# Gates of a mixture of experts: spread over partitions by DMA through DRAM in place of a select matmul

### What does this kernel compute?

```python
logits = jnp.einsum('td,ed->te', x.astype(jnp.float32), gate_w)
probs = jax.nn.softmax(logits, axis=-1)
topk_w, topk_ids = jax.lax.top_k(probs, TOP_K)
topk_w = topk_w / jnp.sum(topk_w, axis=-1, keepdims=True)
gates = jnp.zeros((T, NUM_EXPERTS), jnp.float32).at[jnp.arange(T)[:, None], topk_ids].add(topk_w)
g = jnp.einsum('td,edf->etf', x, w_gate)
u = jnp.einsum('td,edf->etf', x, w_up)
h = jax.nn.silu(g) * u
down = jnp.einsum('etf,efd->etd', h, w_down)
routed = jnp.einsum('te,etd->td', gates, down)
shared = jax.nn.silu(x @ sw_gate) * (x @ sw_up) @ sw_down
out = routed + shared
```

### What does the change do?

The gates stay fp32. Each batch's gates are transposed to 8 rows of `gates_T`; when two batches are there, SP stores them to a DRAM tensor `gates_rows`. For each chunk SP then loads the row of each expert in it back, repeated over that expert's partitions, into one of four slots in `k_rep` (a buffer of the attention stages), up to three chunks ahead. VectorE's second product reads that slot in place of the PSUM bank. The bf16 parts, the select table, what builds it and its matmuls are gone.

```diff
+        gates_rows = nc.dram_tensor("gates_rows", (NX, T), F32, kind="Internal").ap()
...
-        select = sb("select", [P, NX * F], BF16)
...
-        gate1 = sb("gate1", [P, 2, NX])
-        gate_parts = sb("gate_parts", [P, 2, PARTS, NX], BF16)
-        gates_T = sb("gates_T", [P, T], BF16)
+        gates_T = sb("gates_T", [NX, T])
...
+        def spread_of(c):
+            hf, fc = divmod(c, FC)
+            return k_rep[:, 2 * (FCR * hf + fc) % TILES:2 * (FCR * hf + fc) % TILES + 2, :].bitcast(F32)\
+                .rearrange("p t s -> p (t s)")
+        def experts_of(fc):
+            cuts = [P * fc, *(F * e for e in range(NX) if P * fc < F * e < P * fc + P), P * fc + P]
+            return [(a // F, slice(a - P * fc, b - P * fc)) for a, b in zip(cuts, cuts[1:])]
+        SPREAD_OVER = [c for c in range(2 * FC) if c % FC < FCR]
+        spread_at = {}
+        for i, c in enumerate(SPREAD_OVER):
+            at = max(0, SPREAD_OVER[max(0, i - SPREADS + 1)], line.gates_at[2 * (c // FC) + 1] - line.moe0)
+            spread_at.setdefault(at, []).append(c)
...
@@ sync
+                c = s - line.moe0
+                for hf in range(2):
+                    if s == line.gates_at[2 * hf + 1]:
+                        sp.wait_ge(*copied("gates", 2 * hf))
+                        sp.wait_ge(*copied("gates", 2 * hf + 1))
+                        sp.dma_start(gates_rows[:, 512 * hf:512 * hf + 512], gates_T[:, 512 * hf:512 * hf + 512])\
+                          .then_inc(s_rows[hf], 16)
+                for d in spread_at.get(c, []):
+                    hf, fc = divmod(d, FC)
+                    i = SPREAD_OVER.index(d)
+                    sp.wait_ge(s_rows[hf], 16)
+                    if i >= SPREADS:
+                        sp.wait_ge(s_hid, SPREAD_OVER[i - SPREADS] + 1)
+                    for e, rows in experts_of(fc):
+                        n = rows.stop - rows.start
+                        sp.dma_start(spread_of(d)[rows, :],
+                                     gates_rows[e:e + 1, 512 * hf:512 * hf + 512].to_broadcast([n, 512]))\
+                          .then_inc(s_spread[i % SPREADS], 16)
...
@@ gpsimd
-                    link(pool.memset(gates_T[:, :], 0.0))
-                    link(pool.memset(select[:, :], 0.0))
-                    link(pool.memset(select[0:NX, :], 1.0))
...
@@ vector, gates and steps
-                link(dve.tensor_tensor(gate0[:, :, :], chosen[:, :, 0, :], chosen[:, :, 1, :], ALU.add))
...
-                link(dve.tensor_copy(hi, gate0[:, :, :]))
-                link(dve.tensor_tensor(gate1[:, :, :], gate0[:, :, :], hi, ALU.subtract))
-                link(dve.tensor_copy(mi, gate1[:, :, :]))
-                dve.tensor_tensor(lo, gate1[:, :, :], mi, ALU.subtract).then_inc(s_gp, 1)
+                dve.tensor_tensor(gate0[:, :, :], chosen[:, :, 0, :], chosen[:, :, 1, :], ALU.add).then_inc(s_gp, 1)
...
-                        dve.wait_ge(s_e, FCR * (c // FC) + fc + 1)
-                        dve.tensor_tensor(h_, mid[:, :], ps[:, 4, :], ALU.mult).then_inc(s_hid, 1)
+                        dve.wait_ge(*spread_until(c))
+                        dve.tensor_tensor(h_, mid[:, :], spread_of(c), ALU.mult).then_inc(s_hid, 1)
...
@@ tensor
-                    for h in range(2):
-                        last = pe.transpose(area(it, psb)[0:PARTS * NX, P * h:P * h + P],
-                                            gate_parts[:, h, :, :].rearrange("p j e -> p (j e)"), identb[:, :])
+                        last = pe.transpose(dst[0:NX, P * h:P * h + P], gate0[:, h, :], ident[:, :])
...
-                        pe.wait_ge(*copied("gates", 2 * hf + 1))
...
-                    if fc < FCR:
-                        if c >= 1:
-                            pe.wait_ge(s_hid, c)
-                        mm(ps[:, 4, :], select[:, P * fc:P * fc + P], gates_T[:, 512 * hf:512 * hf + 512])\
-                            .then_inc(s_e, 1)
```

More of the change, by code:

```diff
@@ L51 @@
 DOWN_CUT = FC // 2
-PARTS = 3
 SLOT = 32
@@ L67 @@
 NHID = DOWN_LAG + 1
+SPREADS = 4
 MISC = NBANK - 1
@@ L118 @@
 }
-INIT_AT = (1, 0, 2)
+INIT_AT = 1
 FILL = {
@@ L147, in __init__ @@
         self.afterwards = {}
-        for i, s in enumerate(INIT_AT):
-            self.hook(s, "init", i)
+        self.gates_at = {}
+        self.hook(INIT_AT, "init")
         for b in range(1, B):
@@ L166, in __init__ @@
             self.hook(s, "weights", i)
-        self.hook(WEIGHTS_AT[0], "select")
         for unit, at in PAD_AT.items():
@@ L207, in __init__ @@
                 self.add(gates[1], 0, ("gates", b))
+                self.gates_at[b] = gates[1]
             n += PER[a]
@@ L244, in decoder_kernel @@
         ps = stack.enter_context(nc.psum_tensor("ps", [P, NBANK, 512], F32))
-        psb = ps[:, :, :].bitcast(BF16)
+        gates_rows = nc.dram_tensor("gates_rows", (NX, T), F32, kind="Internal").ap()
         res = sb("res", [P, NT, E])
@@ L338, in decoder_kernel @@
         s_heads = sem("head_masks_made")
-        s_sel = sem("select_copied")
+        s_rows = sems("gate_rows_stored", 2)
         s_ident = sem("identity_made")
         s_mask = sem("mask_made")
-        s_const = sem("constants_made")
         s_xn = sem("xn_done")
@@ L364, in decoder_kernel @@
         s_gexp = sem("router_exp")
-        s_gp = sem("gate_parts_done")
+        s_gp = sem("gates_done")
         s_g = sem("gate_proj")
         s_u = sem("up_proj")
-        s_e = sem("gates_spread")
+        s_spread = sems("gates_spread", SPREADS)
         s_silu = sem("silu_done")
@@ L485, in hid_views, with spread_until @@
             return *(h[0:r, n % NHID, :] for h in hid_half), hidden[0:r, n % 2, :]
+        def spread_of(c):
[10 more added lines that the diff above has]
+            spread_at.setdefault(at, []).append(c)
+        def spread_until(c):
+            mine = [x for i, x in enumerate(SPREAD_OVER) if x <= c and (i - SPREAD_OVER.index(c)) % SPREADS == 0]
+            return s_spread[SPREAD_OVER.index(c) % SPREADS], 16 * sum(len(experts_of(x % FC)) for x in mine)
         def splits_x(c):
@@ L546, in _ @@
                 for what, *arg in line.chain.get(s, []):
[L547 to L550, removed]
                     if what == "stack_q":
@@ L610, in _, with init @@
                 pad(0, 0, half)
[L612 to L618, removed]
-                    link(pool.memset(gates_T[:, :], 0.0))
-                    link(pool.memset(select[:, :], 0.0))
-                    link(pool.memset(select[0:NX, :], 1.0))
[L622 to L626, removed]
+            def init():
+                pool.memset(v_s[1][:, :, :], 1.0).then_inc(s_vones, 1)
+                for e in range(NX):
+                    pool.memset(number[:, e:e + 1], float(e))
             for s in range(line.steps):
@@ L741, in copy_item @@
                     b = it[1]
-                    act.wait_ge(s_const, 1)
-                    last = copy(gates_T[0:PARTS * NX, b * S:b * S + S], area(it, psb)[0:PARTS * NX, 0:S])
+                    last = copy(gates_T[:, b * S:b * S + S], src[0:NX, 0:S])
                 last.then_inc(s_item[lane_of[it]], 1)
@@ L881, in gates @@
                                        ALU.mult))
-                link(dve.tensor_tensor(gate0[:, :, :], chosen[:, :, 0, :], chosen[:, :, 1, :], ALU.add))
-                hi, mi, lo = (gate_parts[:, :, j, :] for j in range(PARTS))
                 if i >= 1:
                     dve.wait_ge(*in_psum("gates", GATED[i - 1]))
-                link(dve.tensor_copy(hi, gate0[:, :, :]))
-                link(dve.tensor_tensor(gate1[:, :, :], gate0[:, :, :], hi, ALU.subtract))
-                link(dve.tensor_copy(mi, gate1[:, :, :]))
-                dve.tensor_tensor(lo, gate1[:, :, :], mi, ALU.subtract).then_inc(s_gp, 1)
+                dve.tensor_tensor(gate0[:, :, :], chosen[:, :, 0, :], chosen[:, :, 1, :], ALU.add).then_inc(s_gp, 1)
             def residual(a, b):
@@ L1291, in _ @@
                     pe.wait_ge(s_moe, 16 * (N_WEIGHTS + 1))
-                    pe.wait_ge(s_sel, 16 * (PARTS - 1))
                 if 0 <= c < 2 * FC:
```

### Where does the old version spend its time?

One profiled execution on the slowest core, in us unless ns is written; L12 is line 12 of the kernel. 1 busy time (PEld: TensorE's weight loads), 2 busy tenths in 40 slices (PEclk: granted clock), 3 DMA queues, 4 the chain that ended last, 5 costly groups with the idle time before them and its releaser, 6 DMA issues.

```text
span 398.0 us, 7068 instructions
## 1 busy us (share of the span) xinstructions
PE 367.4 (92%) x2568; PEld 267.6 (67%) x2568; DVE 237.8 (60%) x523; ACT 190.7 (48%) x382; POOL 181.3 (46%) x253
## 2 busy tenths in 40 slices
PE   7789999999989999989779989779999998999995
PEld 7555655566556565567558777567878886888884
DVE  6867565556845794647446865676664574544442
ACT  1212556656635675645214668325455545454441
POOL 3481635564281384456252635613446334445431
PEclk9789999999969999999997999869999999999998
DMA  4517055277205327541540000000000000100001
GB/s 145 190 38 141 4 81 169 85 150 103 77 2 81 59 30 101 62 63 17 85 79 2 4 6 2 2 0 0 3 0 2 0 2 0 55 1 2 0 0 56
DMA packets 9331, 18.88 MB, mean 47 GB/s; under 512 B 1104, under 2 KB 3584, under 8 KB 9296
## 3 DMA queue, kind: packets, MB, share of 16 engines
q1 hardware_dynamic: 8144, 12.37, 18.2%
q10 hardware_dynamic: 1152, 6.05, 4.8%
HBM read 7.50 MB, written 1.05 MB: 21 GB/s over the span
## 4 chain that ended last, share of the span: by engine, by line
PE 61%; DVE 15%; issue 12%; POOL 7%; ACT 3%; DMA 1%; DVEq 0%; POOLq 0%; ACTq 0%
PE ps L1057 36%; PE ps L1063 16%; POOL xn L668 4%; PE ps L1078 3%; DVE neg_row L961 2%; PE ps L1131 2%; DVE neg_row L958 2%; POOL down_half L653 2%; PE ps L1086 2%; POOL up_half L647 1%; DVE newton L227 1%; DVE stats L831 1%; DVE newton L228 1%; DVE low L913 1%; PE ps L1137 1%
## 5 line engine op out<-in xcount | busy, mean ns | idle before, releaser
L637 POOL TENSOR_SCALAR_AFFINE_SELECT probs<-probs 128x512 f32<-128x512 f32 (+1 forms) x112 | 64.3, 587 | 93.8 <-ACT probs L764 75.8
L1063 PE MATMUL ps<-x_half,up_half 128*128 128x512 f32 (+1 forms) x312 | 76.8, 395 | 2.4 <-POOL up_half L647 2.4
L1057 PE MATMUL ps<-q_stack,k_heads 104*128 104x512 f32 (+2 forms) x224 | 69.2, 403 | 0.0
L647 POOL TENSOR_TENSOR up_half<-up_s,up_half 128x512 fp32r<-128x512 f32 (+1 forms) x26 | 32.7, 1257 | 75.1 <-ACT up_half L675 75.1
L1057 PE MATMUL ps<-k_heads,q_stack 96*128 96x512 f32 (+1 forms) x160 | 63.2, 460 | 3.9 <-DVE neg_row L950 1.9
L764 ACT ACTIVATE probs<-ps 128x1024 f32<-128x1024 f32 x48 | 49.1, 1024 | 35.4 <-PE ps L1057 34.9
L1063 PEld LDWEIGHTS ps<-x_half,up_half 128*128 128x128 f32 (+1 forms) x312 | 55.4, 183 | 15.5 <-issue 1.5
L958 DVE TENSOR_REDUCE neg_row<-ps 128x4 f32<-128x1024 f32 x32 | 39.2, 1224 | 30.0 <-PE ps L1057 30.0
L605 POOL TENSOR_SCALAR k_heads<-k_rep,head_mask 104x256 fp32r<-104x256 f32 (+1 forms) x48 | 35.1, 749 | 22.2 <-DVE k_rep L907 19.8
L1063 PE MATMUL ps<-down_half,hid_half 128*128 128x256 f32 (+1 forms) x312 | 44.9, 294 | 0.0
L1057 PE MATMUL ps<-probs,v 128*32 128x256 f32 (+1 forms) x768 | 42.2, 338 | 1.7 <-ACT flat L675 1.0
(11 more groups left out here) (116 smaller groups left out, 526.1 us busy)
## 6 DMA issues: line engine op xcount, KB each, us to landing
q_stack<-high SPq DMA_DIRECT2D x14, 256.0 KB, 5.6
up_s<-in_w_up ACTq DMA_DIRECT2D x4, 792.0 KB, 4.3
k_rep<-high SPq DMA_DIRECT2D x8, 256.0 KB, 5.6
q_stack<-low SPq DMA_DIRECT2D x7, 256.0 KB, 6.0
down<-in_w_down ACTq DMA_DIRECT2D x2, 768.0 KB, 4.8
res<-in_x SPq DMA_DIRECT2D x4, 256.0 KB, 4.2
k_rep<-low SPq DMA_DIRECT2D x4, 256.0 KB, 6.2
out<-res SPq DMA_DIRECT2D x4, 256.0 KB, 2.4
```

The lines of the kernel that those rows point to most:

```text
L637: pool.affine_select(out=blk, in_=blk, compare_op=ALU.is_ge, fill=0.0, base=0, pattern=[[0, 512 // width], [1, P]], channel_multiplier=-1)\
L647: pool.tensor_tensor(lo, w, hi, ALU.subtract).then_inc(s_uplo, 1)
L1057: return pe.matmul(dst, lhsT, rhs, start=start, stop=stop)
L1063: last = pe.matmul(dst, a, b, start=start and k == 0, stop=stop and k == len(todo) - 1, **more)
```

### How fast was the old version?

| | before |
|---|---|
| time, median of 3 runs (us) | 397.24 (396.26 to 398.45) |
| time of the profiled execution (us) | 399.7 |
| its span in the trace (us) | 398.0 |
| TensorE matmul busy (us) | 367.4 (92%) |
| TensorE weight load busy (us) | 267.6 (67%) |
| VectorE, ScalarE, GpSimd busy (us) | 237.8, 190.7, 181.3 |
| MoE steps in the trace (us) | from 268.5 to the end |
| select matmuls | 22, 390 ns each with their fill, first at 271.4 us, last at 380.3 us |

### What was predicted before the run?

TensorE was taken to bound the MoE stage. Savings of 5.1 us (matmuls) and 0.5 us (conversions), in all about 5.5 of 397.2 us, with the DRAM trip hidden, led to 391.9 us expected, between 389.5 and 396.0.

### What happened to the run time?

The kernel now needs 1.1% less time.

| | before | after |
|---|---|---|
| time, median (us) | 397.22 (394.16 to 398.84, 20 runs) | 393.50 (389.52 to 397.32, 20 runs) |
| the same, a second set of runs (us) | 397.01 (17 runs) | 395.12 (12 runs) |
| span of the profiled execution (us) | 398.0; profiled again: 391.3 | 391.3; profiled again: 392.2 |
| its mean granted clock | 0.957; again: 0.986 | 0.981; again: 0.977 |

The ratio after to before is 0.9889 (95% interval 0.9866 to 0.9913) in the first set, and 0.9965 (0.9944 to 0.9987) in the second. The medians take all runs; the ratios leave out those that took over 1.5% longer than the fastest run of the same kernel in its set, 6 of the 20 after the change.

What follows compares the result with a forecast made beforehand.

Steps and rivals of the forecast that it cites:

- 22 matmuls at 0.23 us: MoE stage, both halves: TensorE sets the pace, so taking out all 22 gate-spreading matmuls saves 5.1 us.
- The row that carried the sum: Second-half chain of waits, nothing but TensorE: 24 projection matmuls take 4.17 us, then one gate-spreading matmul adds 0.23 us.
- Taking four conversions per batch away: Four small VectorE conversions per batch go; TensorE stood waiting for them for the last batch, counted as some 0.5 us.
- The trip through DRAM: Gate store plus repeat load, about 5 us: first product just in time, two or three us delay hidden, later loads 13 us ahead.
- 0.4 us of room: MoE chunk: slack between GpSimd's low part landing and TensorE wanting it, 0.63 us before, 0.4 without the select matmul.
- the way to a slower kernel: MoE loop: products delay GpSimd by 0.69 us, stretching chunks 0.06 us; late first gates cost 1 us; 399.6 us, slower chance 0.08.
- The select table built on GpSimd early: Near the kernel's start, beside a stage that TensorE and VectorE set: removing its building was counted as nothing.

### Why was the prediction right in its direction and wrong in its sum?

The forecast was 391.9 us, 5.3 us less than before (its two gains, 5.1 and 0.5 us, add up to 5.6). 393.5 us were measured, and 395.1 us in a second set. The change by itself is worth less: 2.0 us by lines through the spans at equal granted clock, and 2.25 us in the MoE stage of the profiles.

- **TensorE sets the pace in the MoE stage, so 22 matmuls at 0.23 us are worth 5.1 us.** This term held for one half and failed for the other. In the second half of the tokens 65.00 us became 62.63 us, 2.37 us or 0.22 us for each of its eleven matmuls. The first half gained nothing: from its second step on (the clock fell in the first step of two profiles) it took 59.46 us before and 59.79 us after. The row that carried the sum came from the second half and was applied to both. In the first half VectorE also does the norms and gates of the last two batches, and there TensorE waits for the chain VectorE, ScalarE, GpSimd in some steps; with the matmuls alone taken out of the old kernel, that half gained only 0.74 us.
- **Taking four conversions per batch away saves some 0.5 us where TensorE waited for the last batch.** Right in kind, and half the size: that wait went from 0.59 us to 0.35 us. With the matmuls gone and the conversions kept it grew to 1.0 us, so they would have cost more after the change than before.
- **The trip through DRAM is hidden.** Right. The first load was issued 1.9 us after the gate copy began, and with the median of 3.5 us to landing it came 1.1 us before its use; no engine waited for one.
- **VectorE's product from SBUF and GpSimd get in each other's way, with 0.4 us of room.** This was put as the way to a slower kernel, through GpSimd's up subtraction delayed in every chunk by 0.69 us, and the sum has no term for it. That is the step that cost the most. The collision is real, and it is the main reason why the gain was halved, but it works the other way round: mostly the product, begun later, waits for the subtraction (mean 0.92 us against 0.69, 1.54 at worst), and what GpSimd pays, it pays on its other subtraction (mean 1.04 us against 0.74). In the second half both are hidden. In the first, late products hold up ScalarE's cast of the next weights, and TensorE waits. With the product read from PSUM and all else as in the changed kernel, that half took 57.33 us: the collision costs 2.46 us there, as much as the whole change gains. Against the kernel before, that is 2.13 us less, near the 2.3 us that the sum gave to ten matmuls. (The matmuls alone gave 0.74 us; 0.83 us of the difference goes with the wait for the last batch's gates, 0.99 us there and 0.16 us here.)
- **The select table built on GpSimd early counts for nothing.** Right: the old kernel without its select matmuls still builds the table, the changed kernel with its product from PSUM does not, the clock fell alike in their profiles, and the MoE stage began at 265.89 and 265.95 us.

The main cause of the measured outcome is thus 2.37 us of TensorE time in the second half, with nothing from the first, where the collision of VectorE and GpSimd (2.46 us) took back what the matmuls and conversions gave. The medians of the first set stand 3.7 us apart. The rest of that goes, as far as it can be told, with the clock, which the forecast did not weigh (of that set's runs of the kernel before, the clock is known for the profiled one alone): one and the same kernel before had a span of 398.0 us at a mean granted clock of 0.957 and of 391.3 us at 0.986, with the MoE stage beginning 6.7 us apart and lasting equally long. That the first set came so much nearer to the forecast than the change by itself does is luck. What decides where the clock falls in a run was not tried.

### What carries over to other kernels?

Price a removed instruction stage by stage: the same matmul was worth 0.22 us where TensorE ran on end, and 0.07 us (0.74 us for ten, taken out alone) where another chain set some of the steps. Moving an operand of a VectorE operation from PSUM to SBUF is not free when GpSimd works beside it: look at what GpSimd does in the 1.3 us around it, and who waits for both. And where spans of one kernel go with the granted clock, compare stages between two profiles, or runs at equal clock, before explaining a difference of a per cent.

### What did the runs show of the hardware?

A VectorE product of 128x512 fp32 with one operand in PSUM took 0.69 us beside GpSimd's subtraction, and one with both in SBUF up to 1.54 us; operations on two elements a partition took up to 1.23 us in place of 0.16. GpSimd in its turn took 1.19 us in place of 0.74 when it began under such a product. The second to begin pays, by about as long as the first still runs: a product that began with 1.00 us of the subtraction left took 0.85 us longer, one with 0.31 us left 0.18 us, and those that began beside none took 0.69 us, with both operands in SBUF too.

The Trainium skill says this on its page "SBUF — State Buffer", section "SBUF: two separate sides": VectorE with two SBUF inputs and a GpSimd operation that reads SBUF arbitrate for one pair of ports, whichever starts first holds it for the whole instruction, and the other blocks. The traces agree: 1.54 against 0.69 us with SBUF for PSUM as the only difference in the instruction.

The granted clock was not the same in runs of one kernel: from 10 to 20 us it was 0.79 in the first profile of the kernel before and 1.00 in the second, with TensorE 7.7 and 7.6 us busy; where it stood at 0.50 (255 to 260 us of the first profile, the lower of its levels, 1.2 GHz), TensorE had been busy for 3.7 of the 5 us before. That alone does not tell when it falls: in the kernel before without its select matmuls it was busy for 3.6 of those 5 us, and the clock of the next 5 stood at 1.00. The page "TensorE: Matmul & The Clock Gate", section "Part 1: The HAM clock gate", of the Trainium skill says that the number of slow matmuls at a kernel's start varies from run to run. Here the two profiles do not differ in the first 10 us, where the granted clock was 1.00 in both, but from 10 us on.

Loads that repeat one 2 KB row of DRAM over 16 to 128 partitions, 32 to 256 KB each, landed in 1.7 to 4.0 us (median 3.0), and 36 of them cost no engine a wait.
